# Decoder block on Trainium2: where y's turn back and its gate stand among TensorE's products, and the order of norm, splits and GpSimd work at the borders of the stages

## The chip, the cores and the metric

The kernel runs on the 8 cores of one Trainium2 chip. Two cores share a row of the batch: both compute the attention and its feed-forward part for all 512 tokens, and each gives the output of its own half. There is no traffic between cores. The metric is the device time of the slowest core, in microseconds (us).

## The reference

```python
for i in range(2):                                # two layers, x: (512, 512) of one batch row
    xn  = layer_norm(x) * g + b
    q, k, v = xn @ Wq, xn @ Wk, xn @ Wv           # 8 heads of 64
    y   = (q @ k.T * decay_mask) @ v              # retention, per head
    y   = group_norm(y) * gg + gb                 # per head, over its 64 columns
    ret = (silu(xn @ Wg) * y) @ Wo + x
    x   = gelu(layer_norm(ret) @ W1 + b1) @ W2 + b2 + ret
```

Ahead of it the input is normalised, and behind it come a quantised gated MLP on normalised x and a last gated MLP (shared and routed weights, hidden 2048 and 256). The change touches only the two layers above and the order of one weight split ahead of the quantised part.

## The kernel before

All products are made of parts: a float32 operand is split into a rounded high part and a remainder (low part), and a product is three matmuls, high by high, high by low, low by high (`split_product`, L202 to L204). The weights are streamed and split by ScalarE (high part of the second half of a chunk of columns), VectorE (its low part) and GpSimd (both parts of the first half): `split_in` for the weights that x meets (`w_in`, WA), `split_out` for those that lead back to the residual (`w_out`, WB).

A stage (attention or feed-forward part of a layer) is eight items, each a chunk of columns (attention: two heads; feed-forward: 512 hidden columns in four tiles of 128) for one half of the tokens, in the order `ITEMS`: chunks 0 and 1 for the first half, then for the second half, then chunks 2 and 3. Item i of the attention part of layer l has the number n = 8 l + i, the feed-forward items are counted by m in the same way. Each engine has its own program, an order written out by hand, and waits on semaphores that the others count up.

In an attention item TensorE makes keys and values of its rows (`kv_rows`), q (`role`), the values' product of the item before (`values(n - 1)`), transposes of k (`key_turn`), the output product of item n-2 (`attn_out`), the centred sums of item n-1 (`sum_turn`), the scores, and the gate (`role` 3). The group norm of y then goes round the engines: `sum_turn(n)` on TensorE, `y_square` on ScalarE, `y_sum` on VectorE, `y_pow` on GpSimd, `y_scale` on VectorE (gives y's rows, tile y_rows), `turn_back(n)` on TensorE (two transposes, L444), `y_affine` on ScalarE (L872), `gate` on VectorE (L1205), `gated_hi` on ScalarE (L879), `gated_low` on VectorE (low part, L1083, to y_gated_parts), and `attn_out(n)` on TensorE. `add_out` adds the output product of two items to the residual (L1217).

The layer norm of a half of x: `norm_stats` on VectorE (statistics L1109 and L1113, eps L1117), `norm_pow` on GpSimd (L1639), `norm_rows` on VectorE (L1122), `ln_turn` on TensorE (eight transposes, L330), `ln_affine` on ScalarE (L865), `ln_split` on VectorE (a cast L1139 and a low part L1083 for each of two pairs of column tiles, into x_turned), for which the first products of the next items wait in `x_ready`. The norm for a stage's first half is made in item 7 of the stage before it; the one for its second half in item 1 (feed-forward) or items 0 and 1 (attention).

The feed-forward items make four tiles (`ffn_head`), gelu on ScalarE (L969), the high part on GpSimd (`round_high`, L1630), the low part on VectorE (`f_low`, L1083), and the output product of the item before (`ffn_out`). What is left of the attention part's last items (`sum_turn(7)`, `attn_out(6)`, `turn_back(7)`, `attn_out(7)` and their work on the other engines) is done between the tiles of feed-forward items 0 and 1.

## Time and profile before

| what | us |
|---|---|
| median of 3 runs | 525.63 |
| lowest and highest of them | 525.57, 573.52 |
| the profiled execution, time | 525.25 |
| its span on the slowest core (core 4) | 523.5 |
| spans of the 8 cores | 521.6 to 523.5 |

The page of the profile gives the busy time of each engine in the span. PE is TensorE, DVE VectorE, ACT ScalarE, POOL GpSimd and SP SyncE, which issues the loads. All times below are counted in microseconds from the start of the span. In the timeline a line is: start, duration, engine, line of the kernel, operation, what is written and read, shapes, count, and in brackets the idle time of the engine ahead of it with what ended it.

### The profile page before, as it was taken

The page shows a single profiled execution, that of the slowest core. Times are in us where ns is not written, and L with a number is a line of the kernel's source. Part 1 is how long each engine was busy: PE and PEld are TensorE (multiplying, and loading weights), DVE is VectorE, ACT ScalarE, POOL GpSimd, SP SyncE. Part 2 cuts the span into 40 slices and gives each one's busy share as a digit, 9 for nine tenths or more (in the row PEclk, how much of TensorE's full clock was granted, in tenths as well). Part 3 has the DMA queues.
Part 4 walks back from the last instruction along what each step waited for, and adds up shares of the span by engine and source line. Part 5 has one row for each costly group of instructions (what it writes and reads, how often), then busy time and mean ns, then how long its engine had stood idle before and what let it go on. Part 6 is the DMA issues. An engine that isn't in the chain of part 4 may idle for free.

```text
span 523.5 us, 8806 instructions; the slowest of 8 cores (521.6 to 523.5 us)
## 1 busy us (share of the span) xinstructions
PE 498.4 (95%) x3511; PEld 439.1 (84%) x3514; DVE 363.4 (69%) x579; ACT 207.2 (40%) x395; POOL 240.8 (46%) x178
## 2 busy tenths in 40 slices
PE   7799999999999999999999899999999888999997
PEld 3688999888999988989999899899985545999986
DVE  5757766768666166767666786577487985699883
ACT  3245455473333133454544645143421541352320
POOL 1522753673453264226725732652553701574751
PEclk9999999999999999999999999999999999999999
DMA  8503202525223020013107284204023000063521
GB/s 219 211 1 101 102 1 64 179 83 158 84 82 100 21 80 1 1 41 99 65 0 241 78 274 153 100 4 159 1 82 120 1 1 1 1 233 130 185 98 40
DMA packets 10344, 47.07 MB, mean 90 GB/s; under 512 B 1728, under 2 KB 2112, under 8 KB 5952
## 3 DMA queue, kind: packets, MB, share of 16 engines
q1 hardware_dynamic: 10016, 46.42, 26.6%
q8 instruction: 28, 0.46, 0.3%
q10 hardware_dynamic: 288, 0.09, 0.1%
q14 instruction: 12, 0.10, 0.1%
HBM read 45.99 MB, written 0.52 MB: 89 GB/s over the span
## 4 chain that ended last, share of the span: by engine, by line
PE 72%; DVE 9%; POOL 7%; issue 7%; ACT 3%; DMA 1%; SPq 0%; POOLq 0%; ACTq 0%; DVEq 0%
PE bank L202 21%; PE bank L204 20%; PE bank L203 20%; PE bank L437 2%; PE bank L394 2%; POOL ffn_hidden L1630 1%; DMA resid<-x_rows_dram 1%; POOL w_in L1659 1%; PE bank L421 1%; POOL w_in L1650 1%; POOL y_rstd L1634 1%; PE bank L444 1%; PE bank L381 1%; PE bank L794 1%; POOL rstd L1639 1%
## 5 line engine op out<-in xcount | busy, mean ns | idle before, releaser
L202 PE MATMUL bank<-x_turned,w_in 128*128 128x256 f32 x528 | 152.1, 288 | 0.4 <-issue 0.4
L204 PE MATMUL bank<-x_turned,w_in 128*128 128x256 f32 x528 | 149.8, 284 | 0.0
L203 PE MATMUL bank<-x_turned,w_in 128*128 128x256 f32 x528 | 149.8, 284 | 0.0
L202 PEld LDWEIGHTS bank<-x_turned,w_in 128*128 128x128 f32 x528 | 101.5, 192 | 3.6 <-DVE w_in L1083 1.0
L203 PEld LDWEIGHTS bank<-x_turned,w_in 128*128 128x128 f32 x528 | 101.6, 192 | 0.7
L1630 POOL TENSOR_TENSOR ffn_hidden<-hidden,one 128x512 fp32r<-128x512 f32 x41 | 49.8, 1217 | 113.1 <-ACT hidden L969 77.4
L204 PEld LDWEIGHTS bank<-x_turned,w_in 128*128 128x128 f32 x528 | 101.6, 192 | 0.0
L1083 DVE TENSOR_TENSOR ffn_hidden<-hidden,ffn_hidden 128x512 fp32r<-128x512 f32 x41 | 55.5, 1362 | 47.7 <-POOL ffn_hidden L1630 47.7
L202 PE MATMUL bank<-w_out,ffn_hidden 128*128 128x512 f32 x164 | 64.8, 395 | 0.0
L203 PE MATMUL bank<-w_out,ffn_hidden 128*128 128x512 f32 x164 | 64.1, 391 | 0.0
L204 PE MATMUL bank<-w_out,ffn_hidden 128*128 128x512 f32 x164 | 63.9, 390 | 0.0
L1659 POOL TENSOR_TENSOR w_in<-raw_in,w_in 128x1024 fp32r<-128x1024 f32 x24 | 62.5, 2603 | 1.9
L969 ACT ACTIVATE hidden<-bank,params 128x256 f32<-128x256 f32 x64 | 30.2, 474 | 71.3 <-PE bank L204 71.2
L1630 POOL TENSOR_TENSOR w_in<-raw_in,one 128x1024 fp32r<-128x1024 f32 x24 | 45.9, 1912 | 11.8 <-DMA raw_in<-wa_attn_dram 8.6
L1083 DVE TENSOR_TENSOR w_in<-raw_in,w_in 128x1024 fp32r<-128x1024 f32 x24 | 45.0, 1880 | 1.1 <-ACT w_in L849 0.8
L855 ACT ACTIVATE w_out<-raw_out 128x1024 fp32r<-128x1024 f32 (+2 forms) x25 | 30.0, 1199 | 25.5 <-PE bank L204 25.5
L1083 DVE TENSOR_TENSOR w_out<-raw_out,w_out 128x1024 fp32r<-128x1024 f32 (+2 forms) x27 | 37.6, 1391 | 1.9 <-ACT w_out L855 1.8
L202 PE MATMUL bank<-w_in,x_turned 128*128 128x256 f32 x128 | 37.6, 293 | 1.0 <-DVE x_turned L1083 0.7
L204 PEld LDWEIGHTS bank<-w_out,ffn_hidden 128*128 128x128 f32 x164 | 30.8, 188 | 6.7
L203 PE MATMUL bank<-w_in,x_turned 128*128 128x256 f32 x128 | 36.1, 282 | 0.0
L204 PE MATMUL bank<-w_in,x_turned 128*128 128x256 f32 x128 | 36.1, 282 | 0.0
L202 PEld LDWEIGHTS bank<-w_out,ffn_hidden 128*128 128x128 f32 x164 | 30.9, 188 | 6.1 <-issue 0.4
(234 smaller groups left out, 915.7 us busy)
## 6 DMA issues: line engine op xcount, KB each, us to landing
raw_in<-wa_mlp_dram SPq DMA_DIRECT2D x9, 1024.0 KB, 7.6
raw_in<-wa_attn_dram SPq DMA_DIRECT2D x8, 1024.0 KB, 7.3
raw_in<-wa_ffn_dram SPq DMA_DIRECT2D x8, 1024.0 KB, 9.6
raw_out<-wb_ffn_dram SPq DMA_DIRECT2D x8, 1024.0 KB, 6.8
raw_out<-wb_mlp_dram SPq DMA_DIRECT2D x9, 512.0 KB, 4.9
raw_out<-wb_attn_dram SPq DMA_DIRECT2D x8, 256.0 KB, 3.9
quant_area_attn<-quant_w_dram SPq DMA_DIRECT2D x1, 1024.0 KB, 6.7
quant_area_attn<-x_rows_dram SPq DMA_DIRECT2D x1, 1024.0 KB, 11.9
```

Source lines behind the costliest of these rows:

```text
L202: pe.matmul(out_, wh, vh, start=start, stop=False)
L203: pe.matmul(out_, wh, vl, start=False, stop=False)
L204: return pe.matmul(out_, wl, vh, start=False, stop=stop)
L381: mm = pe.matmul(bank[4][:, 0:4 * HEAD], kR[:, part, t, :], v, start=(t, part) == (0, 0), stop=(t, part) == (HT - 1, 1))
L394: mm = pe.matmul(bank[2 + r][:, j * HALF:HALF + j * P], kT[rows, n % 2, kp, keys], qT[rows, n % 2, qp, rest], start=(kp, qp) == (0, 0), st ...
L421: mm = pe.matmul(o[:, rest], vH[:, n % 2, t, r, :, :].rearrange("p s n -> p (s n)"), S_diag[:, r, 0, cols], start=t == 0 and h == 0, stop= ...
L437: mm = pe.matmul(bank[5][:, at_:at_ + HEAD], yT[:, r, t * P:(t + 1) * P], centre[:, :], start=True, stop=True)
L855: act.activation(WB[:, g % 2, 0, 0:n], rawB[:, g % 2, 0:n], ACT.Copy).then_inc(s["wb_hi"], 1)
L969: act.activation(hid[:, ft, :], bank[ft][:, 0:HALF], ACT.Gelu_apprx_tanh, bias=b1[:, l * CHUNKS + c, ft:ft + 1]).then_inc(s["f_gelu"], 1)
L1083: return dve.tensor_tensor(dst, full, f(hi), ALU.subtract)
L1630: return pool.tensor_tensor(hi, full, one[:, 0:1].to_broadcast([P, n]), ALU.mult)
L1659: pool.tensor_tensor(WA[:, g % 2, 1, 0:WSPLIT], rawA[:, g % 2, 0:WSPLIT], f(WA[:, g % 2, 0, 0:WSPLIT]), ALU.subtract).then_inc(s["wa_lo_fi ...
```

## The change

`turn_back(n)` of items 0 to 4 of a layer leaves the end of item n+1 and goes into `kv_rows` of item n+2, between its two tiles of rows; with it `y_affine` on ScalarE and `gate` on VectorE go to the head of item n+2, and `gated_hi` and `gated_low` behind the copy of the keys and the decay of v. `turn_back(5)` stays at the end of item 6. `turn_back(6)` leaves the end of item 7 and goes into the first tile of feed-forward item 0, behind its second k step, with its affine, gate and parts at the head of that item on the other engines.

In feed-forward item 0 `sum_turn(7)`, `attn_out(6)` and `turn_back(7)`, and in item 1 `attn_out(7)`, each stand one tile later; ScalarE's split of w_in, its split of w_out and the affine move one tile too, and VectorE's split of w_in goes ahead of `y_scale(7)`.

In attention item 7 the addition of eps moves from behind the statistics to behind q's and k's low parts. In feed-forward item 7 VectorE's split of w_in moves from ahead of the norm's statistics to behind the rows, and, in the first layer, `ln_split` for the next layer moves ahead of the last `f_low`. GpSimd waits, at the head of the second layer's item 0, until `ln_split` of the first half is done before it splits the next weights.

```diff
 # TensorE, kv_rows(g, h, new_rows, back)
                         mm = split_product(pe, o, hl(XT, k, cols), hl(w, slice(1, 3), k), k == 0, k == KT - 1)
+                    if t == 0 and back >= 0:
+                        turn_back(back)
 # TensorE, attn_item
-                kv_rows(g, h, i in (0, 2))
+                kv_rows(g, h, i in (0, 2), n - 2 if 2 <= i < NI - 1 else -1)
...
-                if i >= 1:
+                if i == NI - 2:
                     turn_back(n - 1)
 # TensorE, ffn_head, behind the product of k
+                    if i == 0 and ft == 0 and k == 1:
+                        turn_back((l + 1) * NI - 2)
 # TensorE, ffn_item
-                    if i == 0 and ft == 0:
+                    if i == 0 and ft == 1:
                         sum_turn(n)
-                    if i == 0 and ft == 1:
+                    if i == 0 and ft == 2:
                         attn_out(n - 1)
-                    if i == 0 and ft == 2:
+                    if i == 0 and ft == 3:
                         turn_back(n)
-                    if i == 1 and ft == 0:
+                    if i == 1 and ft == 1:
                         attn_out(n)
 # ScalarE, attn_item
+                if 2 <= i < NI - 1:
+                    y_affine(n - 2)
                 act.wait_ge(s["a_kv"], n + 1)
...
-                if i == 2:
+                if 2 <= i < NI - 1:
                     gated_hi(n - 2)
...
-                if i >= 1:
+                if i == NI - 2:
                     y_affine(n - 1)
+                    gated_hi(n - 1)
                 if i == NI - 1:
                     y_copy(n)
-                if i >= 2:
-                    gated_hi(n - 1)
 # ScalarE, ffn_item
+                if i == 0:
+                    y_affine(n - 1)
+                    gated_hi(n - 1)
...
                     if i == 0 and ft == 0:
                         y_square(n)
+                    if i == 0 and ft == 1:
                         split_in(chunk_of(2 * l + 1, SPLIT_IN_AT[i]))
-                    if i == 0 and ft == 1:
+                    if i == 0 and ft == 2:
                         split_out(chunk_of(2 * l + 1, SPLIT_OUT_FFN[i]))
-                    if i == 0 and ft == 2:
+                    if i == 0 and ft == 3:
                         y_affine(n)
                         gated_hi(n)
 # VectorE, attn_item
+                if 2 <= i < NI - 1:
+                    gate(n - 2)
                 dve.wait_ge(s["k_copied"], n + 1)
...
-                if i == 2:
+                if 2 <= i < NI - 1:
                     gated_low(n - 2)
                 if i == NI - 1:
...
-                    ln_stats(2 * l + 1, 0)
+                    norm_stats(resid(0), "ln", 2 * (2 * l + 1) + 1, eps=False)
...
                 if i == NI - 1:
+                    norm_eps("ln", 2 * (2 * l + 1) + 1)
                     ln_rows(2 * l + 1, 0)
...
-                if i >= 1:
+                if i == NI - 2:
                     gate(n - 1)
-                if i >= 2:
                     gated_low(n - 1)
 # VectorE, ffn_item
-                if i and i in SPLIT_IN_AT:
+                if i in (3, 4):
                     split_in(chunk_of(2 * l + 1, SPLIT_IN_AT[i]))
...
                 if i == 0:
+                    gate(n - 1)
+                    gated_low(n - 1)
                     y_sum(n)
+                    split_in(chunk_of(2 * l + 1, SPLIT_IN_AT[i]))
                     y_scale(n)
-                    split_in(chunk_of(2 * l + 1, SPLIT_IN_AT[i]))
...
                         ln_stats(2 * l + 2, 0)
                         ln_rows(2 * l + 2, 0)
+                    split_in(chunk_of(2 * l + 1, SPLIT_IN_AT[i]))
...
                 for j in range(2):
+                    if i == NI - 1 and not last and j == 1:
+                        ln_split(2 * l + 2, 0)
                     dve.wait_ge(s["f_hi"], 2 * m + j + 1)
...
-                if i == NI - 1 and not last:
-                    ln_split(2 * l + 2, 0)
 # GpSimd, attn_item
+                if l and i == 0:
+                    pool.wait_ge(s["ln_low"], KT // 2 * (4 * l + 1))
                 if n and i in SPLIT_IN_AT:
                     split_in(chunk_of(2 * l, SPLIT_IN_AT[i]))
```

## Rows read from the trace of the kernel before

**Rows 1.** The page: busy time of the engines; the chain that ended last.

```profile
PE 498.4 (95%) x3511; PEld 439.1 (84%) x3514; DVE 363.4 (69%) x579; ACT 207.2 (40%) x395; POOL 240.8 (46%) x178
...
PE 72%; DVE 9%; POOL 7%; issue 7%; ACT 3%; DMA 1%; SPq 0%; POOLq 0%; ACTq 0%; DVEq 0%
```

**Rows 2.** Waits of TensorE, whole span: us in total, times, longest.

```profile
PE bank L444 <- DVE y_rows L1199: 3.2, 4, 1.2
```

**Rows 3.** Timeline, layer 0, end of attention item 1 and item 2.

```profile
39.76 0.44 PE L444 MATMUL bank<-ident,y_rows 128*128 128x128 f32 x2 [1.15 <-DVE y_rows L1199]
...
46.04 0.47 PE L202 MATMUL bank<-w_out,y_gated_parts 128*128 128x512 f32 x1 [0.16 <-issue]
...
39.62 0.42 DVE L1139 CAST x_turned<-x_affine 128x512 fp32r<-128x512 f32 x1
40.07 0.69 DVE L1083 TENSOR_TENSOR x_turned<-x_affine,x_turned 128x512 fp32r<-128x512 f32 x1
...
45.51 0.42 DVE L1083 TENSOR_TENSOR y_gated_parts<-bank,y_gated_parts 128x256 fp32r<-128x256 f32 x1
```

**Rows 4.** Timeline, layer 0, attention item 7 and the border behind it.

```profile
101.34 0.63 DVE L1117 TENSOR_SCALAR var_eps<-mean_var 128x2 f32<-128x2 f32 x1
101.89 0.74 DVE L1083 TENSOR_TENSOR attn_work<-bank,attn_work 128x256 fp32r<-128x256 f32 x2
102.79 1.00 DVE L1122 TENSOR_SCALAR x_rows<-resid,mean_var,rstd 128x512 f32<-128x512 f32 x2 [0.16 <-POOL rstd L1639]
...
102.78 0.91 PE L394 MATMUL bank<-attn_work 64*128 64x256 f32 x12 [0.81 <-DVE attn_work L1083]
...
103.87 2.38 POOL L1650 TENSOR_TENSOR w_in<-raw_in,w_in 128x1024 fp32r<-128x1024 f32 x1 [1.12 <-DVE x_rows L1122]
...
109.20 0.69 DVE L1083 TENSOR_TENSOR x_turned<-x_affine,x_turned 128x512 fp32r<-128x512 f32 x1
```

**Rows 5.** Timeline, layer 0, feed-forward items 0 and 1.

```profile
111.39 1.07 PE L437 MATMUL bank<-centre_stacked,y_parts 128*128 128x64 f32 x8 [0.41 <-DVE y_gated_parts L1083]
...
120.21 0.47 PE L202 MATMUL bank<-w_out,y_gated_parts 128*128 128x512 f32 x1 [0.35 <-DVE y_gated_parts L1083]
...
128.77 1.03 PE L330 MATMUL bank<-ident,x_rows 128*128 128x128 f32 x8
...
115.82 1.72 DVE L1083 TENSOR_TENSOR w_in<-raw_in,w_in 128x1024 fp32r<-128x1024 f32 x1
...
122.23 1.27 DVE L1217 TENSOR_TENSOR resid<-resid,bank 128x512 f32<-128x512 f32 x2
```

**Rows 6.** Timeline, feed-forward item 7 of layer 0 and the start of layer 1.

```profile
189.30 1.27 DVE L1083 TENSOR_TENSOR w_in<-raw_in,w_in 128x1024 fp32r<-128x1024 f32 x1
...
194.13 0.28 PE L204 MATMUL bank<-x_turned,w_in 128*128 128x256 f32 x1
194.83 1.09 PE L330 MATMUL bank<-ident,x_rows 128*128 128x128 f32 x8 [0.42 <-DVE x_rows L1122]
...
195.59 1.94 ACT L865 ACTIVATE x_affine<-bank,params 128x256 f32<-128x256 f32 x4 [0.67 <-PE bank L330]
...
198.21 2.72 POOL L1659 TENSOR_TENSOR w_in<-raw_in,w_in 128x1024 fp32r<-128x1024 f32 x1
198.60 2.61 DVE L1139 CAST x_turned<-x_affine 128x512 fp32r<-128x512 f32 x1
...
202.09 0.36 PE L202 MATMUL bank<-w_in,x_turned 128*128 128x256 f32 x1 [0.69 <-DVE x_turned L1083]
...
203.15 0.36 PE L202 MATMUL bank<-w_in,x_turned 128*128 128x256 f32 x1
```

**Rows 7.** Timeline of TensorE, feed-forward item 7 of layer 1, the rows' turn.

```profile
385.00 1.06 PE L620 MATMUL bank<-ident,quant_area_attn 128*128 128x128 f32 x8 [0.95 <-DVE quant_area_attn L1122]
```

**Rows 8.** Timeline, layer 0, attention item 3: k's low part and the scores.

```profile
58.28 0.41 DVE L1083 TENSOR_TENSOR attn_work<-bank,attn_work 128x256 fp32r<-128x256 f32 x1
...
59.35 0.91 PE L394 MATMUL bank<-attn_work 64*128 64x256 f32 x12
```

More of the change, by code:

```diff
@@ L347, in role, with kv_rows @@
                 mm.then_inc(s[signal], 1)
-            def kv_rows(g, h, new_rows):
+            def kv_rows(g, h, new_rows, back):
                 w = WA[:, g % 2, :, :].rearrange("p s (r k n) -> p s r k n", r=4, k=KT)
@@ L1103, in split_out_half, with norm_eps, norm_stats @@
                     ins.then_inc(s["wb_lo"], 1)
-            def norm_stats(src, kind, idx, part=range(HT)):
+            def norm_eps(kind, idx, part=range(HT)):
+                cols = slice(part[0], part[-1] + 1)
+                dve.tensor_scalar(ve[:, cols], mv[:, cols, 1], EPS, None, ALU.add).then_inc(s["norm_eps"], 1)
+            def norm_stats(src, kind, idx, part=range(HT), eps=True):
                 number = norm_number(kind, idx)
@@ L1115, in norm_stats @@
                 dve.wait_ge(s["norm_aggr"], number + 1)
-                cols = slice(part[0], part[-1] + 1)
-                dve.tensor_scalar(ve[:, cols], mv[:, cols, 1], EPS, None, ALU.add).then_inc(s["norm_eps"], 1)
+                if eps:
+                    norm_eps(kind, idx, part)
             def norm_rows(dst, src, kind, idx, part=range(HT)):
@@ L1319, in ffn_item @@
                 last = l == LAYERS - 1
-                if i and i in SPLIT_IN_AT:
+                if i in (3, 4):
                     split_in(chunk_of(2 * l + 1, SPLIT_IN_AT[i]))
-                if i < 2:
-                    add_out(n - 1 + i, "a_out", "a_added")
+                if i == 1:
+                    add_out(n, "a_out", "a_added")
                 if i == 0:
+                    gate(n - 1)
+                    gated_low(n - 1)
                     y_sum(n)
+                    split_in(chunk_of(2 * l + 1, SPLIT_IN_AT[i]))
                     y_scale(n)
-                    split_in(chunk_of(2 * l + 1, SPLIT_IN_AT[i]))
                 if i == 1:
```

## The prediction

> **What bounds the kernel now.** I read the page's busy times first: TensorE has work in 95% of the span, VectorE in 69%, GpSimd in 46%, and the chain that ended last runs through TensorE for 72% of the span [rows 1]. So a microsecond counts only where TensorE stands still. The waits view of TensorE says what it stands still for: the transpose of y's rows (`turn_back`, L444) is among the largest entries, 3.2 us in four waits [rows 2]. The timeline then gives each stop its place. A bracket counts from the modelled end of the matmul before; matmuls of 256 columns are listed with 0.28 us but start every 0.12 us, so a stop costs its bracket and 0.16 us: the one at 194.83 follows a start at 194.13, 0.70 us less one spacing of 0.12, which is 0.58 = 0.42 + 0.16 [rows 6]. The question for every part of the change is: which wait ends last once this stop is gone?
>
> **Part 1, y's turn back inside the next item's K/V products (items 2 to 6 of each layer).** No instruction is added; two transposes move from the end of item n-1 to the middle of item n's first products. They wait only at the end of item 1: 1.15 + 0.16 = 1.31 us in layer 0 [rows 3], about as much in layer 1. What is late next is the new rows of x. Item 2's first products need the second half's `XT`, and VectorE runs the second pair of `ln_split` behind `y_scale`, in both kernels: its low part ends at 40.07 + 0.69 = 40.76 [rows 3]. TensorE now does two k steps, stops for that pair until 40.9 as before, and still has the two transposes (about 0.2 us) to do. So it comes out 0.2 us later, not 1.3 us earlier. Then comes the stop ahead of `attn_out(0)`, 0.16 us bracket and about 0.2 more by the spacing, which ends with `gated_low` on VectorE at 45.93 [rows 3]; VectorE's and ScalarE's orders up to there are unchanged, so this stop takes up the 0.2 us. Sum for the item 1 and 2 border: **0**, in both layers.
>
> In items 3 to 6 nothing waited at the old place. ScalarE's `gated_hi` (about as long as `gated_low`, 0.42 us [rows 3]) now stands behind the copy of the keys, ahead of a weight split in items 3 and 4, and VectorE's `gated_low` behind the decay of v. Queued behind them are q's high part, then `k_low`, for which TensorE's scores wait. In item 3 `k_low` ends at 58.69 and the scores begin at 59.35 [rows 8]: 0.66 us of slack against at most 0.42 us. I take **0**; the bounds are 0 and, if that slack were not there, +0.4 for each of ten items.
>
> **Part 2, the eps addition of item 7's norm moved behind q's and k's low parts.** It takes 0.63 us there and stands ahead of the two low parts that end at 102.63, for which TensorE's scores stop (0.81 us bracket) [rows 4]. Without it the low parts end 0.55 us earlier. But the norm itself is then later: eps begins after 102.08, and the rows of x followed its end by 0.82 us (102.79 - 101.97), GpSimd's power between them. An addition on two elements needs no 0.63 us; I take 0.2, as no work of GpSimd lies beside it there, which puts the rows at 103.1 where they began at 102.79: +0.3 us [rows 4]; with 0.63 it were +0.7. Everything behind them moves with them: the masks, ScalarE's diagonal parts and affines, GpSimd's rest of the weight split (2.38 us from 103.87), `diag_low` and y's power, `y_scale`, and the second pair of `ln_split`, which ended at 109.89 and now ends at 110.2 [rows 4]. The first products of the feed-forward part need that pair. TensorE gains 0.55 at the scores and gives it back in front of them: the border is reached **0.3 us later**. The transposes now stand inside these products, after two k steps, and cost nothing there, since TensorE waits for the pair anyway.
>
> **Part 3, item 0 of the feed-forward part, each attention piece one tile later.** `sum_turn(7)` stopped for 0.41 + 0.16 us and `attn_out(7)` for 0.35 + 0.16 us [rows 5]. One tile of 1.44 us (12 products at 0.12) more in front of each covers both. Up to the end of item 1's second tile TensorE is therefore at 0.3 - 0.57 - 0.51 = -0.8 us, and about -0.6 with a small stop of 0.2 us that remains. But `attn_out(7)` itself starts later, at about 121.1 instead of 120.21: `sum_turn(7)` moves from 111.39 to 112.5 (first tile done at 111.05, one tile more), `turn_back(7)` behind two more tiles and the 1.4 us of `attn_out(6)` to 117.7, ScalarE's affine behind the fourth gelu to 118.4, and the gate, half of a split of w_out and `gated_low` (some 0.45, 1.2 and 0.42 us, with the handovers) to 121.0. VectorE then has `f_low` and the two additions, which ended at 123.50 and now end at about 123.9 [rows 5]; statistics, power and rows follow without slack to the transposes of x's second half at 128.77 [rows 5]. TensorE reaches that place 0.6 us early and waits; it goes on about 0.2 us late. **Sum of parts 2 and 3: +0.2 for each layer, +0.4 in all**, bounds -2.0 a layer (all three stops of rows 4 and 5 gained, 0.97 + 0.57 + 0.51) and +0.9.
>
> **Part 4, the norm ahead of the weight split in item 7 of the feed-forward part.** VectorE's split of 1.27 us at 189.30 stands ahead of the statistics [rows 6]; behind them come eps, power and rows, and TensorE stops 0.42 + 0.16 = 0.58 us for the rows. They are wanted 0.58 us earlier and come up to 1.27 us earlier, as the statistics follow the split without idle time: **-0.6**. In layer 1 the same order holds up the rows for the quantised stage by 0.95 + 0.16 = 1.11 us [rows 7], against a split as long as this one: **-1.1**. The split itself lands about 4 us later, at 195; the matmuls that read these weights begin at 200.7, and SP's reload of the raw buffer, queued behind it, feeds item 3 of the next layer, tens of microseconds away.
>
> **Part 5, GpSimd's next split held until x's new halves are split, and these ahead of the last `f_low`.** At 198.60 a cast to `x_turned` takes 2.61 us, beside GpSimd's subtraction from 198.21 to 200.93 [rows 6]; the same cast takes 0.42 us at 39.62 [rows 3]. TensorE then stops 0.69 + 0.16 = 0.85 us at 202.09 and 0.28 us more at 203.15 [rows 6]. ScalarE's four affines, 1.94 us from 195.59 [rows 6], then run from about 195.0 to 197.0; a cast and a low part (0.42 + 0.69 [rows 3]) behind them, with GpSimd held, and the pair before, give x's halves by about 198.5, two microseconds before TensorE can begin (202.09 - 0.85 - 0.58 = 200.7). So **-1.1**. Behind GpSimd's new wait are its own split (4.6 us, now from 198.4 to 203) and `v_low`, wanted at 206: hidden; the weights of item 1 are wanted at 212. If that cover were gone the split would cost its 4.6 us less the 3 us to spare. The last `f_low` ends near 199 to 201 and is read at 205.
>
> The Trainium skill's page "SBUF — State Buffer", section "SBUF: two separate sides", says that VectorE and GpSimd share one port pair as "an exclusive lock, not a bandwidth split", held for a whole instruction by whoever comes first. The 2.61 us cast, ending just after GpSimd does, agrees. The rule speaks against part 3 too, which is the third rival below.
>
> **Sum.** -0.6 - 1.1 - 1.1 + 0.4 = -2.4 us. The profiled execution took 525.25 us (span 523.5), 0.4 below the median of the three, 525.63; against that median the forecast is **523.2 us**. A measurement of this kernel tells about 2% (10.5 us) from no change; this is 0.5%.
>
> **Rivals.**
> First, the attention border pays as well. For it: three stops there do disappear, and my chain leaves only tenths between being behind and being ahead. Against it: the additions and the norm follow `attn_out(7)` with no idle time. Price: up to 2.05 us a layer instead of +0.2, so 525.6 - 2.8 - 4.1 = 518.7, half of it 521. Chance 0.22.
> Second, slower: the interior items. The affine and the gate now wait for a transpose in the middle of the K/V products and the pair of `gated` parts stands among the copies that lead to the scores. If more than the 0.66 us of slack is used up, TensorE stops up to 0.4 us in each of ten items: 523.2 + 4 = 527.2. It decides where `k_low` ends after the scores could start. Chance 0.12.
> Third, VectorE's split of w_in in feed-forward item 0, now ahead of `y_scale`, loses to GpSimd's rounding. In the trace it took 1.72 us instead of 1.27 there [rows 5]. Then `y_scale(7)` comes about 0.9 us late, and half to all of it reaches the transposes of x: +0.5 to +0.9 a layer, 524.2 to 525. By my times VectorE starts first. Chance 0.15. (The Trainium skill's rule named above would make it a matter of who starts first, too.)
> Fourth, the layer border gives nothing, because another wait stands behind (the last `f_low`, the split weights): 525.6 to 526. Against it are the 2 us to spare. Chance 0.06.
> Fifth, all stops at the borders go, twelve microseconds: 513.6. It needs the pair of x at item 2 to come earlier, which no edit does. Chance 0.03. A loss over 2% would need a stop of 1 us in every item: 0.02.
>
> **How the numbers follow.** The forecast has 0.40. The range reaches from 519.0, into the first rival, to 526.0, over the third and fourth; outside lie the second rival, the fifth and a part of the first, about 0.2. Faster by over 2% 0.04, within 2% 0.93, slower by over 2% 0.03.
>
> **What the new profile would show.** Right: no stop at the first transposes of x in feed-forward item 7 nor at the first products of layer 1, the cast near 0.42 us, no wait of L620's line on the rows; the stop ahead of item 2 turned from y's rows to `x_turned`, of about the same end; the stop ahead of item 7's scores down to 0.3, and a new one of 0.5 to 0.9 us at the transposes of x's second half in feed-forward item 1. Wrong: items 3 to 6 longer than before, or the second half's transposes not waiting.

## The result, and the profile after

| | before | after |
|---|---|---|
| median of 9 runs each, us | 525.57 | 524.11 |
| ratio, 95% interval | | 0.9973, 0.9962 to 0.9984 |
| profiled execution: time, span of the slowest core | 525.25, 523.5 | 523.64, 521.9 |

The change makes the kernel 1.5 us faster, 0.27%; the interval is -0.8 to -2.0 us. One of the nine runs of each kernel (573.52 and 552.82 us), and one of the two of `e4_part45` and of `e9_gelu_wait` below (551.24 and 574.11 us), fell in a slower state, and the interval and the times of these experiments are those of the other runs. The forecast was 523.2, 2.4 us faster. A difference this small has to be read stretch by stretch, because the start-up differs by some microseconds from core to core and from run to run: item 1's last K/V product began at 29.64 us on the slowest core after and at 30.34 before. I take a stretch as the time between the starts of two named products of TensorE in the trace, which leaves the start-up out. All rows but two repeat to 0.08 us on the other cores: the first one is 55.96 to 56.60 us on the cores before and 56.08 to 56.62 after, because item 1 to item 2 still differs with the start-up, and with it the sum from item 1 on is 365.64 to 366.34 before and 364.88 to 365.45 after.

| stretch, TensorE, us | before | after | difference | forecast |
|---|---|---|---|---|
| item 1's last K/V product to item 6's, layer 0 | 56.56 | 56.57 | 0.0 | 0 |
| the same, layer 1 | 55.69 | 55.72 | 0.0 | 0 |
| item 7's last K/V product to the end of feed-forward item 2, layer 0 | 40.72 | 41.36 | +0.64 | +0.2 |
| the same, layer 1 | 40.70 | 41.39 | +0.69 | +0.2 |
| feed-forward items 3 to 7, layer 0 | 56.10 | 56.10 | 0 | 0 |
| last tile of feed-forward item 7 to item 0's last K/V product of layer 1 | 11.12 | 9.21 | -1.91 | -1.7 |
| last tile of layer 1 to its last output product | 12.83 | 12.47 | -0.36 | -1.1 |
| everything from item 1 of layer 0 to there | 366.26 | 365.34 | -0.92 | -2.4 |
| from there to the last product of the kernel | 123.23 | 123.26 | 0.0 | 0 |

The page's busy times, the answer to the first line of [rows 1]:

```profile
PE 498.3 (95%) x3511; PEld 439.2 (84%) x3514; DVE 352.5 (68%) x579; ACT 207.2 (40%) x395; POOL 243.3 (47%) x178
```

VectorE's busy time fell by 10.9 us with the same 579 instructions, and the kernel gained 1.5: VectorE's time is mostly hidden. The waits view of TensorE, which had 3.2 us at y's turn [rows 2]:

```profile
PE bank L202 <- DVE x_turned L1092: 6.2, 9, 1.8
PE bank L330 <- DVE x_rows L1136: 1.5, 2, 0.7
...
PE bank L624 <- ACT hidden L977: 0.6, 1, 0.6
```

No entry is left for `turn_back` or `sum_turn`. In their place `x_turned` has grown from 0.7 us in one wait before to 6.2 in nine (1.8 of it at the start of the kernel), there are two new waits of 0.74 us on x's rows, and the last item's wait is for ScalarE's `hidden`, where it was for the rows [rows 7].

Items 1 and 2, the answer to [rows 3]:

```profile
38.53 0.36 PE L202 MATMUL bank<-w_in,x_turned 128*128 128x256 f32 x1 [0.65 <-DVE x_turned L1092]
40.20 0.35 PE L202 MATMUL bank<-w_in,x_turned 128*128 128x256 f32 x1 [0.71 <-DVE x_turned L1092]
40.99 0.38 PE L446 MATMUL bank<-ident,y_rows 128*128 128x128 f32 x2
...
38.90 0.42 DVE L1153 CAST x_turned<-x_affine 128x512 fp32r<-128x512 f32 x1
39.36 0.69 DVE L1092 TENSOR_TENSOR x_turned<-x_affine,x_turned 128x512 fp32r<-128x512 f32 x1
```

The turn back has no bracket any more, but the products ahead of it stop twice, 0.65 and 0.71 us, each at the low part of one pair of x. Attention item 7 and the border, the answer to [rows 4]:

```profile
101.34 0.16 DVE L1117 TENSOR_SCALAR var_eps<-mean_var 128x2 f32<-128x2 f32 x1
102.31 1.00 DVE L1136 TENSOR_SCALAR x_rows<-resid,mean_var,rstd 128x512 f32<-128x512 f32 x2 [0.81 <-POOL rstd L1658]
...
101.57 0.90 PE L396 MATMUL bank<-attn_work 64*128 64x256 f32 x12 [0.27 <-DVE attn_work L1092]
...
107.92 0.36 PE L202 MATMUL bank<-x_turned,w_in 128*128 128x256 f32 x1 [0.43 <-DVE x_turned L1092]
...
109.58 0.36 PE L202 MATMUL bank<-x_turned,w_in 128*128 128x256 f32 x1 [0.48 <-DVE x_turned L1092]
...
108.74 0.69 DVE L1092 TENSOR_TENSOR x_turned<-x_affine,x_turned 128x512 fp32r<-128x512 f32 x1
```

To compare these with the rows of before, add 0.68 us, the lead of this core at item 7's last K/V product (96.63 against 97.31). The eps addition takes 0.16 us behind the low parts instead of 0.63, the scores' stop fell from 0.81 to 0.27, and x's second pair is done at 109.43 + 0.68 = 110.11 instead of 109.89. As at item 2, the first products of the feed-forward part now stop for each of the two pairs of x (0.43 and 0.48 us), where before TensorE stopped once, for y's turn. Feed-forward items 0 and 1, the answer to [rows 5], with ScalarE's, VectorE's and GpSimd's work on the way:

```profile
111.80 1.00 PE L439 MATMUL bank<-centre_stacked,y_parts 128*128 128x64 f32 x8
...
120.72 0.47 PE L202 MATMUL bank<-w_out,y_gated_parts 128*128 128x512 f32 x1 [0.53 <-DVE y_gated_parts L1092]
128.70 0.52 PE L330 MATMUL bank<-ident,x_rows 128*128 128x128 f32 x3 [0.74 <-DVE x_rows L1136]
...
115.77 1.92 ACT L859 ACTIVATE w_out<-raw_out 128x2048 fp32r<-128x2048 f32 x1 [0.87 <-PE bank L204]
117.94 0.53 ACT L876 ACTIVATE bank<-bank,params 128x256 f32<-128x256 f32 x1
...
118.84 1.40 DVE L1092 TENSOR_TENSOR w_out<-raw_out,w_out 128x1024 fp32r<-128x1024 f32 x1
...
122.23 1.27 DVE L1231 TENSOR_TENSOR resid<-resid,bank 128x512 f32<-128x512 f32 x2
...
118.12 1.04 POOL L1649 TENSOR_TENSOR ffn_hidden<-hidden,one 128x512 fp32r<-128x512 f32 x1 [1.43 <-ACT hidden L977]
```

`sum_turn(7)` no longer stops. `attn_out(7)` still does, 0.53 us at 120.72 + 0.68 = 121.40, where it was 0.35, and there is a new stop of 0.74 us at the turn of x's rows, at 128.70 + 0.68 = 129.38 against 128.77. Ahead of the affine (117.94) ScalarE splits w_out until 117.69, while the turn back, from which the affine reads, was issued at 116.94. The layer border, the answer to [rows 6]:

```profile
194.21 1.03 PE L330 MATMUL bank<-ident,x_rows 128*128 128x128 f32 x8
...
195.96 0.65 DVE L1153 CAST x_turned<-x_affine 128x512 fp32r<-128x512 f32 x1 [0.53 <-ACT x_affine L869]
197.25 0.42 DVE L1153 CAST x_turned<-x_affine 128x512 fp32r<-128x512 f32 x1
...
198.48 2.28 POOL L1649 TENSOR_TENSOR w_in<-raw_in,one 128x1024 fp32r<-128x1024 f32 x1 [2.15 <-DVE x_turned L1092]
```

No stop is left: x's rows are turned without a bracket, the casts take 0.65 and 0.42 us where one took 2.61, and GpSimd begins its split behind them. The last item, the answer to [rows 7]:

```profile
383.35 1.09 PE L624 MATMUL bank<-ident,quant_area_attn 128*128 128x128 f32 x8 [0.56 <-ACT hidden L977]
...
380.74 1.71 DVE L1136 TENSOR_SCALAR quant_area_attn<-resid,mean_var,rstd 128x512 f32<-128x512 f32 x2 [0.81 <-POOL rstd L1658]
...
382.82 0.47 ACT L977 ACTIVATE hidden<-bank,params 128x256 f32<-128x256 f32 x1 [0.96 <-PE bank L204]
```

The rows are done at 380.74 + 1.71 = 382.45, and TensorE begins only at 383.35, 0.06 us behind the end of the last gelu.

### The profile page after: what moved, and what is told of

Its sections match the earlier page's. It is cut to its first block, busy times and chain, and to the rows that moved or that the text cites. A ratio compares the mean times of both kernels' runs of the same rounds, so it can differ in the third digit from the quotient of the medians.

```text
span 521.9 us, 8809 instructions; the slowest of 8 cores (520.5 to 521.9 us)
## 1 busy us (share of the span) xinstructions
PE 498.3 (95%) x3511; PEld 439.2 (84%) x3514; DVE 352.5 (68%) x579; ACT 207.2 (40%) x395; POOL 243.3 (47%) x178
## 4 chain that ended last, share of the span: by engine, by line
PE 75%; DVE 10%; POOL 5%; issue 4%; ACT 3%; DMA 2%; SPq 0%; POOLq 0%; ACTq 0%; DVEq 0%
PE bank L202 22%; PE bank L204 21%; PE bank L203 21%; PE bank L439 2%; PE bank L396 2%; DMA raw_in<-wa_attn_dram 2%; DVE x_rows L1136 1%; PE bank L423 1%; POOL w_in L1669 1%; POOL y_rstd L1653 1%; POOL rstd L1658 1%; PE bank L383 1%; ACT w_out L859 1%; ACT x_affine L869 1%; DVE x_turned L1092 1%
## 5 line engine op out<-in xcount | busy, mean ns | idle before, releaser
L1649 POOL TENSOR_TENSOR ffn_hidden<-hidden,one 128x512 fp32r<-128x512 f32 x41 | 51.4, 1257 | 111.7 <-ACT hidden L977 76.0
L1092 DVE TENSOR_TENSOR ffn_hidden<-hidden,ffn_hidden 128x512 fp32r<-128x512 f32 x41 | 53.8, 1322 | 48.0 <-POOL ffn_hidden L1649 48.0
L1092 DVE TENSOR_TENSOR w_in<-raw_in,w_in 128x1024 fp32r<-128x1024 f32 x24 | 43.8, 1827 | 4.6 <-ACT w_in L853 2.6
L202 PE MATMUL bank<-w_in,x_turned 128*128 128x256 f32 x128 | 38.1, 298 | 4.5 <-DVE x_turned L1092 4.4
L204 PE MATMUL bank<-w_in,x_turned 128*128 128x256 f32 x128 | 36.8, 287 | 0.0
L203 PE MATMUL bank<-w_in,x_turned 128*128 128x256 f32 x128 | 36.7, 287 | 0.0
```

Source lines behind the costliest of these rows:

```text
L202: pe.matmul(out_, wh, vh, start=start, stop=False)
L203: pe.matmul(out_, wh, vl, start=False, stop=False)
L204: return pe.matmul(out_, wl, vh, start=False, stop=stop)
L1092: return dve.tensor_tensor(dst, full, f(hi), ALU.subtract)
L1649: return pool.tensor_tensor(hi, full, one[:, 0:1].to_broadcast([P, n]), ALU.mult)
```

## The experiments

The first four kernels are the kernel before with one part of the change each, the fourth with two; the others start from one of these or from the changed kernel. Those without an interval were timed once or twice, and they are read by their stretches. Lines and stretches are those of core 0 where no other core is named; those of the kernel before are core 4's.

**Part 1 alone** (`e1_part1`): the turn back of items 0 to 4 inside the next products.

```diff
-                kv_rows(g, h, i in (0, 2))
+                kv_rows(g, h, i in (0, 2), n - 2 if 2 <= i < NI - 1 else -1)
-                if i >= 1:
+                if i >= NI - 2:
                     turn_back(n - 1)
```

> Before with part 1 alone (y's turn back and gate of items 0 to 4 inside the next item's K/V products). My theory: nothing. The step from item 1's K/V products to item 2's grows by 0.2 us (the stop turns into the wait for x's second pair) and the stop ahead of attn_out(0) shrinks by 0.2 us, in both layers; items 3 to 6 keep their length to 0.05 us. Rival (the stop that is removed is gained): 1.3 us shorter in each layer. Rival (interior items pay): items 3 to 6 longer, up to 0.4 us each.

525.59 us against 525.62 on the same chip. Item 1's last K/V product to item 2's took 12.88 us instead of 12.66, item 2's to item 6's 43.73 instead of 43.90; all else is as before. So part 1 is worth nothing, and it shows the pair of +0.2 and -0.2 that the change has. The interior items are not slower, which fells the second rival.

**Part 2 alone** (`e2_part2`): eps behind q's and k's low parts in item 7.

```diff
-                    ln_stats(2 * l + 1, 0)
+                    norm_stats(resid(0), "ln", 2 * (2 * l + 1) + 1, eps=False)
+                    norm_eps("ln", 2 * (2 * l + 1) + 1)
                     ln_rows(2 * l + 1, 0)
```

> Before with part 2 alone (the eps addition behind q's and k's low parts in attention item 7). My theory: the scores of item 7 start 0.5 us earlier and all of it is given back ahead of the feed-forward products, which need the second pair of x: their third k step comes 0.2 to 0.3 us later than before, counted from item 7's K/V products. As the transposes of y still stand ahead of the products here, the border as a whole is 0.2 to 0.3 us longer in each layer. Rival (the stop at the scores is gained): 0.5 us shorter.

525.46 us. The two stops of TensorE that it touches, the scores and y's turn, and then y's turn in the kernel before, where item 7's last K/V product began at 97.31 us, here at 96.50:

```profile
101.44 0.91 PE L394 MATMUL bank<-attn_work 64*128 64x256 f32 x12 [0.28 <-DVE attn_work L1083]
...
108.29 0.44 PE L444 MATMUL bank<-ident,y_rows 128*128 128x128 f32 x2 [0.94 <-DVE y_rows L1204]
```

```profile
108.89 0.44 PE L444 MATMUL bank<-ident,y_rows 128*128 128x128 f32 x2 [0.53 <-DVE y_rows L1199]
```

The brackets were 0.81 and 0.53 before. The half microsecond won at the scores is given back by y's turn and more, which comes 11.79 us behind the last K/V product instead of 11.58: the stretch to feed-forward item 2 took 40.90 us instead of 40.72 in layer 0 and 40.94 instead of 40.70 in layer 1, +0.2 a layer where the forecast had +0.3.

**Part 3 alone** (`e3_part3`): the attention pieces of feed-forward items 0 and 1 one tile later.

```diff
-                    if i == 0 and ft == 0:
+                    if i == 0 and ft == 1:
                         sum_turn(n)
-                    if i == 1 and ft == 0:
+                    if i == 1 and ft == 1:
                         attn_out(n)
```

> Before with part 3 alone (feed-forward items 0 and 1: the attention pieces one tile later, turn_back(6) inside the first tile, the split of w_in ahead of y_scale(7)). From item 7's K/V products to the end of feed-forward item 2 the changed kernel takes 0.64 us longer than before in each layer. My theory: attn_out(7) comes late by a chain through ScalarE's split of w_out and this part carries it, +0.4 to +0.5 us a layer, with a stop ahead of the transposes of x's second half; the first two tiles end 0.7 us or more earlier. Rival (part 2 carries the loss): this part alone gives 0.5 to 1 us a layer.

526.63 us. 41.18 and 41.19 us, +0.46 and +0.49 a layer. The stop ahead of `sum_turn(7)` went, but the one ahead of `attn_out(7)` grew from 0.35 to 0.53 us and a new one of 0.74 us came ahead of x's rows, the same brackets as in the changed kernel. It is the part that costs, and with the +0.2 of part 2 it makes up the whole +0.64 and +0.69.

**Parts 4 and 5 alone** (`e4_part45`): the norm ahead of the weight split in feed-forward item 7, and GpSimd's hold.

```diff
+                    split_in(chunk_of(2 * l + 1, SPLIT_IN_AT[i]))   # VectorE: behind the rows
+                if l and i == 0:                                    # GpSimd
+                    pool.wait_ge(s["ln_low"], KT // 2 * (4 * l + 1))
```

> Before with parts 4 and 5 alone (in feed-forward item 7 the norm ahead of the weight split, x's split ahead of the last low part, GpSimd's next split held). My theory: the border of the two layers 1.9 us shorter and the last item 0.35 us shorter, as in the changed kernel, and nothing lost elsewhere: 2.2 us faster than before, 0.9 us faster than the changed kernel. Rival (the gain needs the other parts): less than 1.9 us.

523.84 us. The layer border took 9.23 us instead of 11.12, the last item 12.46 instead of 12.83, nothing else moved. The whole gain of the change is here, and without parts 2 and 3 it would be larger.

**The hold taken away** (`e8_no_hold`): parts 4 and 5 without GpSimd's wait.

```diff
-                if l and i == 0:
-                    pool.wait_ge(s["ln_low"], KT // 2 * (4 * l + 1))
```

> Parts 4 and 5 without GpSimd's new wait ahead of its split at the head of the second layer. My theory (one of VectorE and GpSimd holds the other up for whole instructions): the split's two instructions, 1.9 and 2.7 us, meet the four instructions that write x's halves, which end 1 to 3 us later than with the hold, at least one of them lengthened to over 1.5 us, and of the 1.9 us that the border of the layers gains, 0.3 to 1.0 us is lost. Rival (the moved split and the early ln_split alone do it): 1.9 us as with the hold.

525.00 us; the border took 10.33 us, so the hold is worth 1.10 of the 1.9 and the order of norm and split the other 0.8. VectorE, GpSimd and TensorE at the border:

```profile
196.45 2.27 DVE L1083 TENSOR_TENSOR x_turned<-x_affine,x_turned 128x512 fp32r<-128x512 f32 x1
198.64 2.61 DVE L1139 CAST x_turned<-x_affine 128x512 fp32r<-128x512 f32 x1
...
196.10 2.07 POOL L1631 TENSOR_TENSOR w_in<-raw_in,one 128x1024 fp32r<-128x1024 f32 x1
198.25 2.72 POOL L1660 TENSOR_TENSOR w_in<-raw_in,w_in 128x1024 fp32r<-128x1024 f32 x1
...
202.13 0.36 PE L202 MATMUL bank<-w_in,x_turned 128*128 128x256 f32 x1 [0.89 <-DVE x_turned L1083]
```

Both VectorE instructions began inside one of GpSimd's and ended 0.3 to 0.6 us behind its end, though alone they take 0.69 and 0.42 us. (That is what the Trainium skill's page "SBUF — State Buffer", section "SBUF: two separate sides", says of the shared port pair: whoever starts first keeps it for a whole instruction.)

**x's pairs ahead of y's work in item 1** (`e5_pairs_first`): parts 1, 4 and 5, and in item 1 on VectorE:

```diff
+                if i == 1:
+                    ln_split(2 * l, 1)
                 if 1 <= i < NI - 1:
                     y_sum(n - 1)
...
-                if i == 1:
-                    ln_split(2 * l, 1, (0,))
-                    y_scale(n - 1)
-                    ln_split(2 * l, 1, (2,))
...
-                    if i >= 2:
+                    if i >= 1:
                         y_scale(n - 1)
```

> Before with parts 1, 4 and 5, and in attention item 1 both pairs of x split on VectorE ahead of y's sum, with y_scale behind the first mask. My theory: part 1 gained nothing because item 2's products wait for x's second pair, which stood behind y_scale; with the pair ahead of it the stops of 0.8 and 0.9 us between items 1 and 2 go, and a stop of 0.2 to 0.5 us ahead of attn_out(0) is left: 1.3 to 1.7 us shorter in each layer from item 1's to item 6's K/V products than with parts 4 and 5 alone. Rival (the chain of y itself binds: its turn back, now wanted inside item 2's products, comes too late): the stop moves into the middle of these products and under 0.5 us is gained.

519.76 us. The low part of the second pair, y's rows, and y's turn:

```profile
36.40 0.69 DVE L1087 TENSOR_TENSOR x_turned<-x_affine,x_turned 128x512 fp32r<-128x512 f32 x1
...
38.74 0.42 DVE L1203 TENSOR_TENSOR y_rows<-bank,y_rstd 128x256 f32<-128x256 f32 x1 [0.16 <-POOL y_rstd L1638]
...
39.22 0.44 PE L446 MATMUL bank<-ident,y_rows 128*128 128x128 f32 x2
```

The pairs are done at 37.1 us, the products ahead of the turn run without a stop, and items 1 to 6 take 54.82 and 53.95 us, 1.74 a layer less than before (on the other cores layer 0 takes 53.88 to 54.86, layer 1 the same as here). It bears out the first step of the prediction: with y's turn out of the way, x's second pair is what holds item 2, and part 1 pays only once that pair comes earlier. Part 1 has its share in it: y's rows are ready at 39.16 us, 1.56 behind the first product of item 2 (37.60), so with its turn in the old place TensorE would still stop there. The new order of the pairs without part 1 was not run.

**The half split behind y's low part** (`e7_halves_behind`): the changed kernel, and on VectorE in feed-forward item 0:

```diff
                         gate(n)
-                        split_out_half(chunk_of(2 * l + 1, SPLIT_OUT_FFN[i]), 0)
                         gated_low(n)
+                        split_out_half(chunk_of(2 * l + 1, SPLIT_OUT_FFN[i]), 0)
                         split_out_half(chunk_of(2 * l + 1, SPLIT_OUT_FFN[i]), 1)
```

> The changed kernel with VectorE's first half of the w_out split in feed-forward item 0 behind gated_low(7) instead of ahead of it. My theory: attn_out(7) then starts without its stop of 0.69 us, but the two halves now end no earlier, so f_low, the additions, the norm and the transposes of x's second half keep their time to 0.3 us: nothing is gained from item 7 to feed-forward item 2, since VectorE's queue of work sets the end. Rival (attn_out(7)'s own lateness sets the end): 0.6 us or more gained in each layer.

527.92 us, slower. The stop ahead of `attn_out(7)` is gone (item 0's last tile to item 1's takes 7.35 us instead of 8.11), but that ahead of x's rows grew from 0.74 to 1.87, and the stretch is 41.73 us on core 0, 0.37 more than with the change. So the order of split and low part only moves the stop: the additions wait for VectorE's whole row of work behind the affine. The rest of the loss stands in stretches at a lower granted clock. First core 3, its turn of x's rows and one row of the windows view for the 3.4 us behind it (window, its length, busy time of TensorE, its weight load, VectorE, ScalarE and GpSimd with counts, granted clock, DMA share, GB/s), then the same window on core 0:

```profile
129.39 1.67 PE L330 MATMUL bank<-ident,x_rows 128*128 128x128 f32 x8 [1.88 <-DVE x_rows L1136]
...
129.70:133.10 3.40, 3.40 (x13) 2.91 (x12) 2.42 (x6) 2.80 (x5) 0.00 (x0) 0.50 0.04 14
```

```profile
129.70:133.10 3.40, 3.26 (x19) 2.87 (x20) 2.65 (x5) 2.53 (x5) 0.00 (x0) 1.00 0.57 238
```

After the same stop (1.88 and 1.87 us) core 3 ran for 3.4 us at half the clock, 1.2 GHz, and core 0 went on at 2.4. On core 3 the stretch from item 1's last tile to item 2's then took 15.81 us instead of 14.19, in both layers, on cores 5 and 6 in layer 1. No core of the changed kernel has such a stretch behind its start-up. It is one execution, and what decided on which cores the clock fell is open.

**The split that stands ahead of the affine, cut** (`e12_short_split`): the changed kernel, and ScalarE's split of w_out in feed-forward item 0 of layer 1 on a quarter of its columns; the high parts of the other columns are not made anew there.

```diff
-                        split_out(chunk_of(2 * l + 1, SPLIT_OUT_FFN[i]))
+                        split_out(chunk_of(2 * l + 1, SPLIT_OUT_FFN[i]), 512 if l else None)
```

> The changed kernel, with ScalarE's split of w_out in item 0 of the feed-forward part cut from 2048 to 512 columns in layer 1 alone (the high parts of the other columns are left as they were, which leaves out part of the computation; layer 0 is unchanged and serves as the comparison). The split took 1.92 us there, waited for the attention part's product of item 6 and stood ahead of the fourth gelu and the affine of y's last item. Theory A, it is what makes the chain to the last attention product later than forecast: the split takes about 0.5 us, the affine comes 0.4 to 0.6 us earlier than in layer 0, the stop ahead of the last attention product falls from 0.69 us to 0.1 to 0.3, the one ahead of x's second half from 0.90 to 0.3 to 0.5, and layer 1's stretch from the last K/V products to the eighth plus fourth tile takes 0.4 to 0.6 us less than layer 0's 41.36. Theory B, the gate and the half split on VectorE beside GpSimd's rounding are the price: the affine moves, but the stop ahead of x's second half stays above 0.7 us, and the stretch takes at most 0.2 us less.

Layer 0 is the comparison in the same run. Core 5, the turn back, the split, the affine and the turn of x's rows, first layer 0, then layer 1:

```profile
115.94 0.38 PE L446 MATMUL bank<-ident,y_rows 128*128 128x128 f32 x2
127.71 1.06 PE L330 MATMUL bank<-ident,x_rows 128*128 128x128 f32 x8 [0.75 <-DVE x_rows L1136]
114.77 1.92 ACT L859 ACTIVATE w_out<-raw_out 128x2048 fp32r<-128x2048 f32 x1 [0.87 <-PE bank L204]
116.95 0.53 ACT L876 ACTIVATE bank<-bank,params 128x256 f32<-128x256 f32 x1
...
301.72 0.38 PE L446 MATMUL bank<-ident,y_rows 128*128 128x128 f32 x2
313.06 1.06 PE L330 MATMUL bank<-ident,x_rows 128*128 128x128 f32 x8 [0.74 <-DVE x_rows L1136]
300.55 0.64 ACT L859 ACTIVATE w_out<-raw_out 128x512 fp32r<-128x512 f32 x1 [0.87 <-PE bank L204]
302.30 0.53 ACT L876 ACTIVATE bank<-bank,params 128x256 f32<-128x256 f32 x1
```

From the turn back to the affine it is 1.01 us in layer 0 and 0.58 in layer 1, and from the turn back to x's rows 11.77 and 11.34: the 0.43 us goes through to the end. Tile 3 to tile 7 took 7.70 us instead of 8.11, and the bracket ahead of `attn_out(7)` fell from 0.53 to 0.10 us. The stretch of layer 1 was 40.95 us, 0.44 less than in the changed kernel and 0.25 more than before. The size came as theory A had it. Its stop ahead of x's rows did not: it stays at 0.74, because TensorE had gained the same 0.4 us ahead of it. The total, 525.52 us, is that of core 4, which had two stretches at half the clock in its start-up and reached item 1's last K/V product at 32.35 us, core 5 at 28.61; it says nothing of the edit. The split held the affine in the kernel before as well, where the turn back, the split and the affine stand so:

```profile
116.61 0.38 PE L444 MATMUL bank<-ident,y_rows 128*128 128x128 f32 x2
...
115.44 1.92 ACT L855 ACTIVATE w_out<-raw_out 128x2048 fp32r<-128x2048 f32 x1 [0.97 <-PE bank L204]
...
117.61 0.53 ACT L872 ACTIVATE bank<-bank,params 128x256 f32<-128x256 f32 x1
```

From the turn back to the affine it was 1.00 us there too. So the 0.44 us is what a shorter split gives, and not something that the change lost.

**GpSimd's rounding held in the last item** (`e6_q_hold`): parts 4 and 5, and

```diff
                     if l == LAYERS - 1:
                         norm_pow("qn", 0)
+                        pool.wait_ge(s["qn_rows"], 1)
```

> Parts 4 and 5, and GpSimd's first rounding in the last feed-forward item held until the norm's rows are written. In the changed kernel the first rows instruction of the second layer's last item takes 1.26 us instead of 0.55, beside a GpSimd rounding that starts 0.07 us before it, and TensorE stops 0.72 us for the rows. My theory: both rows instructions take about 0.55 us and the last item is 0.7 us shorter than with parts 4 and 5 alone. Rival (the norm's own length binds): no change.

523.22 us, and the last item took 12.46 us, as with parts 4 and 5 alone:

```profile
379.98 1.00 DVE L1122 TENSOR_SCALAR quant_area_attn<-resid,mean_var,rstd 128x512 f32<-128x512 f32 x2 [0.81 <-POOL rstd L1640]
...
382.59 1.09 PE L620 MATMUL bank<-ident,quant_area_attn 128*128 128x128 f32 x8 [0.56 <-ACT hidden L969]
```

The rows took 1.00 us instead of 1.71 and were done at 380.98, and TensorE waited until 382.59 all the same. My theory, that the rows beside GpSimd's rounding kept the missing 0.7 us, was wrong; the bracket names ScalarE's gelu.

**The wait for the last gelu** (`e9_gelu_wait`): parts 4 and 5, and in the quantised stage's first transposes

```diff
-                pe.wait_ge(s["f_gelu"], FT * LAYERS * NI)
+                pe.wait_ge(s["f_gelu"], FT * LAYERS * NI - 2)
```

> This is the kernel with parts 4 and 5 alone, and one number changed: the first transposes of the quantised stage wait for the first two gelus of the last item instead of all four. Of the four banks that they write, two are the gelu's banks 0 and 1, the other two are used by nothing of this item. Theory A, the last gelu is the floor that kept 0.7 of the 1.1 us from the last item: with parts 4 and 5 alone the stretch from the last tile to the end of the last feed-forward products took 12.47 us, with TensorE standing 0.72 us (and 0.16 by the spacing) until 383.35 while the rows were done at 382.45; now TensorE goes on about 0.04 to 0.1 us after its last tile, the stretch takes 11.6 to 11.7 us, and the whole 523.0. Theory B, something else holds the transposes (the rows' own end beside GpSimd's rounding, or the maxima of the weights): 12.4 to 12.5 us as before, 523.8.

522.85 us, and the last item 11.69 us, 0.77 less than with parts 4 and 5 alone:

```profile
381.47 1.04 PE L620 MATMUL bank<-ident,quant_area_attn 128*128 128x128 f32 x8
...
379.58 1.71 DVE L1122 TENSOR_SCALAR quant_area_attn<-resid,mean_var,rstd 128x512 f32<-128x512 f32 x2 [0.81 <-POOL rstd L1640]
381.67 0.48 ACT L969 ACTIVATE hidden<-bank,params 128x256 f32<-128x256 f32 x1 [0.96 <-PE bank L204]
```

The transposes now begin ahead of the last gelu and without a bracket, theory A. **With the hold as well** (`e10_both`, the diffs of the last two together)

> The kernel of the wait for two gelus, and GpSimd's rounding held until the rows are done as well (the hold that changed nothing alone). Theory A: the rows are then done at about 381.0, long before the last tile ends, but with them done at 382.45 they are hardly late either: the stretch takes 11.6 us, at most 0.1 us less than without the hold. Theory B, in which the rows beside GpSimd are the second floor: 0.3 us or more less than without the hold. If neither wait is the floor, 12.4 to 12.5 us.

the item took 11.67 us, 0.02 less: the rows, done at 379.58 + 1.71 = 381.29 without the hold, had been in time for the transposes at 381.47. Its one run took 523.62 us, on a core that reached item 1's last K/V product at 32.17.

**The parts that pay** (`e11_best`): the edits of `e5_pairs_first`, `e6_q_hold` and `e9_gelu_wait` together; parts 2 and 3 are left out.

> The parts that paid, put together: part 1 with x's pairs ahead of y's sums and rows in item 1 (the border of items 1 and 2 took 1.8 us less for each layer), parts 4 and 5 (1.9 us at the layer border, 0.4 in the last item), the wait for two gelus and the hold of the rounding (0.8 more); parts 2 and 3 left out. If they add up: 519.8 us, the time of the same kernel without the last two edits, less 0.8 is 519.0, a ratio of 0.987 to the kernel before. If the gelu's wait is no floor: 519.8, 0.989. If a shorter stop only moves on to the next one: 520 or more.

519.23 us against 525.92, ratio 0.9869, interval 0.9847 to 0.989. The stretches add up: 1.77 + 1.74 at items 1 to 6, 1.90 at the layer border, 1.15 in the last item, 6.6 us of the 6.7 measured (stretches of core 0). It is the fastest of the kernels here, about 1% ahead of the changed one, and still within 2% of the one before.

## Why the prediction was right in the whole, and which of its steps missed

The forecast of 523.2 us was 0.9 too low, inside its range, and the case came out as forecast: most of what the stops promised is not paid. Two steps missed, both towards a smaller gain. Point by point:

- **Part 1, nothing at items 1 and 2 and nothing inside**: as forecast, in both layers. `e5_pairs_first` shows the reason. I expected the products to run two k steps and wait for one pair; they wait for both pairs, one after the other, and the sum of +0.2 at item 2 and -0.2 behind it is the forecast one.
- **Part 2, the border 0.3 us later**: 0.2 in the stretch alone (`e2_part2`), and 110.11 against 109.89 for x's second pair.
- **Part 3, the term that was mis-sized.** Parts 2 and 3 were put at +0.2 a layer and measured +0.64 and +0.69. The stop of `sum_turn(7)` went as forecast and the new one came where forecast, 0.74 us where 0.5 to 0.9 was named. But I had the affine at 118.4, and it came at 117.94 + 0.68 = 118.62; and the half split at 1.2 us, and it took 1.40 beside GpSimd's rounding (118.12 to 119.16); so `attn_out(7)` came at 121.40 instead of 121.1 and its stop, forecast at 0.2 with the spacing, was 0.69 (bracket 0.53), and the additions ended at 124.18 instead of 123.9. And I let x's rows come only 0.2 us late for additions 0.4 late, as if 0.2 were to spare; they came 0.61 late for additions 0.68 late, so 0.07 was to spare. The affine is the first of these. I put it 0.7 us behind the turn back (117.7 to 118.4), and it came 1.00 us behind it (116.94 to 117.94), as it had before the change (116.61 to 117.61). ScalarE's split of w_out needs the buffer that `attn_out(6)` reads; both moved by one tile, and the split stands ahead of a gelu and of the affine in either kernel (`e12_short_split`), so the distance moved along, and I had taken it too short. The half split is the second, 1.40 us where it took 1.22 in the trace of before, at 118.52; how much of this 0.18 reaches the end was not measured. That layer 1 with the short split stands at +0.25, near the +0.2 of the forecast, says nothing for the forecast, since the short split takes away a wait that was there before the change as well.
- **Part 4 at the layer border, -0.6, and part 5, -1.1**: together -1.91 against -1.7. The hold is worth 1.10 (`e8_no_hold`); the order of norm and split 0.8 instead of 0.6. The missing 0.2 was in my price of a stop: the product behind a stop is itself followed late, by 0.17 and 0.19 us instead of 0.11 to 0.12 (194.83 to 195.00, 202.09 to 202.28 and 203.15 to 203.34 in the trace of before), some 0.07 at each of the three stops of this border, and I had counted only the bracket and 0.16.
- **Part 4 in the last item, -1.1, missed**: -0.36. The step that failed is that the whole stop is paid back once the rows come early, as if the transposes waited for nothing else: they also wait for the last gelu, whose end (383.29) came 0.8 us behind the rows' (382.45). It is plain in the code, a few lines above the wait for the rows, and in the trace of before it was hidden, since the rows came later still. Lowering that wait gave the other 0.77 us (`e9_gelu_wait`).
- **The rivals.** First, the attention border pays as well: it costs. Second, interior items slower: not so, items 3 to 6 with the border ahead of them came out at 0.0. Third, VectorE's split of w_in loses to GpSimd's rounding: VectorE began first and took 1.23 us, and the rounding, 1.75, paid; a smaller harm, 0.18 us, came on another split, beside the next rounding. Fourth and fifth fell with the layer border, which gave all it had, and with item 2, which gave nothing.
- **The sum.** The forecast's -2.4 was -0.92 in the stretches; the two terms that missed, 0.93 us in parts 2 and 3 and 0.74 in the last item, less 0.2 at the layer border, make 1.5 of difference. The medians have -1.5, and their interval reaches from -2.0 to -0.8; where the 0.5 us between stretches and medians lies, start-up or chance, is open.

## What to carry to other kernels

When a stop is removed, list every other thing its instruction waits for, with the time at which each is done now: here the pair of x behind y's turn, and the last gelu behind the rows, each took the place of the wait that was taken away, and clearing these (the order of five steps on VectorE, a number in one wait) gave more than the whole change. When steps are moved later together, read the distances between them off the old trace, with what makes them: the affine stood 1.00 us behind the turn back in both kernels, for a split that waits for a buffer, and that distance moved along. And price a shift at its end: TensorE's gain ahead of a place where it waits for a chain is worth nothing, only the chain's own shift counts.

## What the runs showed of the hardware

- VectorE's instructions on two operands of SBUF, its casts and the norm's rows are held for as long as a GpSimd instruction runs that began before: the low part 2.27 us instead of 0.69, the cast 2.61 instead of 0.42, the rows 1.71 for two instead of 1.00. GpSimd's power on 4 elements is an exception: in the changed kernel a low part took its 0.69 us from 37.69, inside a power from 37.40 to 38.53. The norm's statistics are not held either: two took 1.29 us from 99.74, beside GpSimd's subtraction from 98.36 to 100.76, and 1.27 from 190.50, with GpSimd idle (both in the kernel before). Nor are those that read or write a bank: 0.43 us for the gate at 118.50, beside GpSimd's rounding from 118.12 to 119.16, and the same 0.43 at 109.70, with GpSimd's from 109.51.
- It goes the other way too: GpSimd's rounding from 114.94, beside VectorE's split from 114.56, took 1.75 us instead of 1.04.
- TensorE's stop of 1.9 us ahead of x's rows (`e7_halves_behind`) was followed by 3.4 us at 1.2 GHz in 4 of 16 cases (core 3 in both layers, cores 5 and 6 in one). In the profiled executions of the other kernels no core had such a stretch in the layers from item 2 of layer 0 on, behind stops of up to 1.18 us. In `e7_halves_behind` the reordering that gathered two stops into one cost 0.37 us a layer, and 1.6 us more where the clock fell.
